# Two fifths of the attention units form their exponent in a PSUM bank instead of on VectorE

## The chip, the cores and the metric

The kernel runs on one core of one Trainium2 chip. The metric is the device time of one execution in microseconds, the median of several runs. The engines are TensorE (PE in the profile, its weight loads PEld), VectorE (DVE), ScalarE (ACT), GpSimd (POOL) and the queue of SyncE (SP). All of them work at the same time and wait for each other on semaphores.

## What is computed

A graph network with two parts on 6250 nodes of 128 features and 200000 edges sorted by their target. The first part (an edge network with a segment maximum) is not touched. The second is two layers of graph attention:

```python
def _gat_conv(x, W, att_src, att_dst, bias, src, dst, n_nodes):
    h = x @ W
    a_src = h @ att_src
    a_dst = h @ att_dst
    e = a_src[src] + a_dst[dst]
    e = jnp.where(e > 0, e, NEG_SLOPE * e)      # NEG_SLOPE = 0.2
    m = jax.ops.segment_max(e, dst, num_segments=n_nodes)
    ex = jnp.exp(e - m[dst])
    denom = jax.ops.segment_sum(ex, dst, num_segments=n_nodes)
    alpha = ex / denom[dst]
    out = jax.ops.segment_sum(alpha[:, None] * h[src], dst, num_segments=n_nodes)
    return out + bias
```

Both layers are followed by a relu, and each part by a residual and a layer norm.

## The kernel before

The attention of a layer is not done edge by edge. The targets are cut into 62 tiles of 128 rows, and eight tiles make a "super" (seven supers of eight tiles, an eighth of six). The 6250 sources are 49 blocks of 128. A **unit** is one super against one source block, so a layer has 8 x 49 = 392 units, and `u` runs over them, `i, h = divmod(u, 49)`. For a unit, the matrix of all exponents of 128 sources (partitions) against 1024 targets (columns) is formed densely, multiplied by the number of edges between each pair (a table of 8-bit counts that was written to memory earlier), and multiplied with the 128 x 129 table of projected rows of this source block (the last column is ones, and gives the denominator).

With a source's score s and a target's score d and maximum m, the exponential wanted is exp(max(s + d, 0.2 (s + d)) - m). Before the loop of a super, TensorE and ScalarE spread the two target rows x = d - m and y = 0.2 d - m over all partitions (`spread_round`, L1688, and `copy_round`, L829: two rounds that find the targets' places, two for x and two for y, six in all). Then each unit takes:

- ScalarE, `exponents` (L839): E = exp(x + s) at L846 and F = exp(y + 0.2 s) at L849, two passes over 1024 columns.
- VectorE, `weigh` (L1360): max(E, F) at L1364. Then `mask` (L1366): min with a cap, times the counts, at L1375. Two passes over 1024 columns.
- TensorE, `add_unit` (L1707): eight f32 matmuls of 128 x 129 at L1714, one for each tile, that add to eight sums in PSUM. The trace shows every f32 matmul as two records. The sums of a super lie in three of six banks, those of the next super in the other three.

E has three buffers, F two, the masked matrix `a_ring` three. While a super runs, the eight sums of the super before it are flushed, one in every five units: TensorE spreads the tile's targets (`spread_target`, L1513 through a helper), VectorE makes two 128 x 128 masks (L1385, L1388), ScalarE copies the sum (`copy_sums`, L855), TensorE adds rows of equal target (L1727, L1730), ScalarE copies the result (`copy_runs`, L862) and GpSimd stores it. The rounds of the next super are run in between too. Every engine's order is written out by hand; the places of the rounds and of the flush come from the numbers in L124 and L125, and `ACT_AHEAD` and `DVE_AHEAD` say how many units later in their own order ScalarE and VectorE do their part.

## Time and profile before

| | us |
|---|---|
| median of 3 runs | 5444.97 |
| lowest and highest | 5435.86, 5446.95 |
| the profiled execution | 5443.9 |
| its span in the trace | 5442.6 |
| attention loop of layer 0, first mask to last | 3131.6 to 4055.1 |
| attention loop of layer 1, first mask to last | 4442.9 to 5366.5 |

The trace has one row for each instruction; its views group them by line, by stretch of time, or list them in order. An engine's "busy" time counts overlapping records once. The recorded duration of one instruction is longer than the distance to the next one's start when instructions overlap in the engine's pipeline, so the distance of starts says what an instruction takes of its engine.

### The profile page before, as it was taken

The page shows a single profiled execution, that of the slowest core. Times are in us where ns is not written, and L with a number is a line of the kernel's source. Part 1 is how long each engine was busy: PE and PEld are TensorE (multiplying, and loading weights), DVE is VectorE, ACT ScalarE, POOL GpSimd, SP SyncE. Part 2 cuts the span into 40 slices and gives each one's busy share as a digit, 9 for nine tenths or more (in the row PEclk, how much of TensorE's full clock was granted, in tenths as well). Part 3 has the DMA queues.
Part 4 walks back from the last instruction along what each step waited for, and adds up shares of the span by engine and source line. Part 5 has one row for each costly group of instructions (what it writes and reads, how often), then busy time and mean ns, then how long its engine had stood idle before and what let it go on. Part 6 is the DMA issues. An engine that isn't in the chain of part 4 may idle for free.

```text
span 5442.6 us, 98620 instructions
## 1 busy us (share of the span) xinstructions
PE 4292.8 (79%) x35974; PEld 3738.9 (69%) x35974; DVE 3983.7 (73%) x6059; ACT 2783.5 (51%) x3925; POOL 2191.9 (40%) x2116
## 2 busy tenths in 40 slices
PE   4388888888888888888649488888878948888884
PEld 2267776666666677677537388888876738888884
DVE  3266666666666666666548399999986849999997
ACT  1033333333333333333320099999972039999996
POOL 4777777676676667667520300011120030011111
PEclk9688888898888988888869799999999969999997
DMA  4367666666666666666727312222225712122221
GB/s 138 108 182 201 183 195 187 187 192 183 187 187 186 184 192 188 183 190 187 187 66 242 107 49 59 60 67 63 62 58 147 233 41 58 59 63 63 62 65 47
DMA packets 774548, 721.12 MB, mean 132 GB/s; under 512 B 106780, under 2 KB 642388, under 8 KB 774221
## 3 DMA queue, kind: packets, MB, share of 16 engines
q10 hardware_dynamic: 383570, 310.71, 21.0%
q1 hardware_dynamic: 322714, 271.27, 16.9%
q0 software_dynamic: 67936, 135.03, 8.4%
q8 instruction: 174, 2.85, 0.2%
q14 instruction: 154, 1.25, 0.1%
HBM read 539.16 MB, written 177.56 MB: 132 GB/s over the span
## 4 chain that ended last, share of the span: by engine, by line
PE 35%; DVE 24%; issue 21%; another core or an unknown queue 8%; ACT 6%; ACTq 2%; DMA 2%; POOL 1%; SPq 0%; DVEq 0%; POOLq 0%
DVE ring_b L1375 14%; PE ps L1583 12%; DVE work L1364 6%; PE ps L1546 5%; PE ps L1556 5%; PE ps L1545 3%; PE ps L1566 3%; ACT work L849 2%; ACT ring_a L753 1%; ACT work L846 1%; PE ps L1714 1%; DMA work<-low_rows 1%; DVE tab_flat L1143 1%; PE ps L1663 1%
## 5 line engine op out<-in xcount | busy, mean ns | idle before, releaser
L589 POOL DMA_INDIRECT ring_a<-Q_table,late x1563 | 1671.9, 1070 | 783.7 <-issue 409.4
L1714 PE MATMUL ps<-tab_flat,ring_b 128*128 128x129 f32 x12152 | 1496.1, 281 | 82.0 <-DVE ring_b L1375 79.4
L1714 PEld LDWEIGHTS ps<-tab_flat,ring_b 128*128 128x128 f32 x12152 | 1433.1, 196 | 123.9 <-DVE ring_b L1375 121.8
L1583 PEld LDWEIGHTS ps<-work,tab_flat 128*128 128x128 bf16 x7936 | 785.4, 143 | 491.8 <-issue 472.2
L1583 PE MATMUL ps<-work,tab_flat 128*128 128x49 bf16 x7936 | 900.5, 273 | 229.0 <-issue 127.8
L1364 DVE TENSOR_TENSOR work<-work 128x1024 f32<-128x1024 f32 (+1 forms) x784 | 931.4, 1188 | 112.8 <-ACT work L849 109.2
L1116 DVE TENSOR_TENSOR_SCAN work<-ring_b,work,ps 128x512 f32<-128x512 bf16 x391 | 498.5, 1275 | 692.6 <-remote 311.7
L846 ACT ACTIVATE work<-work,scores 128x1024 f32<-128x1024 f32 (+1 forms) x784 | 879.6, 1122 | 135.9 <-DVE ring_b L1375 110.9
L1375 DVE SCALAR_TENSOR_TENSOR ring_b<-work,ring_a 128x1024 f32<-128x1024 f32 (+1 forms) x784 | 929.2, 1185 | 3.4 <-PE ps L1714 2.8
L753 ACT ACTIVATE ring_a<-ps 128x490 uint8<-128x490 f32 x806 | 467.2, 593 | 899.9 <-remote 414.2
L849 ACT ACTIVATE work<-work,slope_src 128x1024 f32<-128x1024 f32 (+1 forms) x784 | 868.0, 1107 | 0.0
L1143 DVE TENSOR_TENSOR tab_flat<-digit_of,ring_b 128x1280 bf16<-128x1280 bf16 x806 | 647.0, 803 | 200.7 <-PE ps L1583 107.9
L646 POOL DMA_DIRECT2D run_rows<-ring_b x124 | 67.7, 546 | 1673.4 <-ACT ring_b L862 1649.3
L1546 PE MATMUL ps<-work 128*128 128x128 f32 x3126 | 634.6, 304 | 14.2 <-issue 13.3
L1545 PE MATMUL ps<-ident,ring_a 128*128 128x128 f32 x1563 | 478.4, 306 | 198.3 <-issue 118.6
L1546 PEld LDWEIGHTS ps<-work 128*128 128x128 f32 x3126 | 555.6, 221 | 15.6 <-issue 14.9
L701 ACT ACTIVATE work<-ps 128x512 f32<-128x512 f32 x392 | 234.7, 599 | 586.8 <-PE ps L1546 233.5
L1556 PE MATMUL ps<-work,W 128*128 128x512 f32 (+1 forms) x784 | 470.1, 682 | 30.6 <-issue 17.8
L1545 PEld LDWEIGHTS ps<-ident,ring_a 128*128 128x128 f32 x1563 | 250.0, 160 | 219.5 <-issue 136.0
L837 ACT ACTIVATE work<-ps 128x512 f32<-128x512 f32 x64 | 36.1, 564 | 591.1 <-issue 263.7
L638 POOL DMA_INDIRECT node_tops<-run_tops,end_i x98 | 92.4, 943 | 605.2 <-DMA run_tops<-late 576.0
L1145 DVE TENSOR_TENSOR work<-column_of,ring_b 128x490 bf16<-128x490 bf16 x806 | 326.0, 404 | 0.0
(262 smaller groups left out, 4589.7 us busy)
## 6 DMA issues: line engine op xcount, KB each, us to landing
work<-low_rows SPq DMA_DIRECT2D x312, 320.0 KB, 4.3
ring_b<-rank_rows ACTq DMA_DIRECT2D x194, 512.0 KB
run_max<-tab_flat ACTq DMA_DIRECT2D x194, 512.0 KB
ring_a<-counts SPq DMA_DIRECT2D x98, 896.0 KB, 5.0
work<-P_compact SPq DMA_DIRECT2D x787, 64.0 KB
work<-P_compact ACTq DMA_DIRECT2D x776, 64.0 KB
counts<-ring_a ACTq DMA_DIRECT2D x62, 784.0 KB
ring_a<-Q_table,late POOLq DMA_INDIRECT x1563
```

Of the source, the lines that this page charges most:

```text
L589: pool.indirect_dma_start(out=q_ring[:, g % RING, j - j0, :], out_offset=None, in_=Q_table, in_offset=bass.IndirectOffsetOnAxis(ap=srcT_i[ ...
L753: scalar.activation(count_tile[:, tau % 2, :, r0:r1], bank[:, 0:(r1 - r0) * NB].rearrange("p (r h) -> p h r", h=NB), ACT.Copy).then_inc(ba ...
L846: scalar.activation(e_ring[:, u % 3, 0:n], x_rows[:, i % 2, 0:n], ACT.Exp, bias=scores[:, h, 0:1])
L849: scalar.activation(f_ring[:, u % 2, 0:n], y_rows[:, i % 2, 0:n], ACT.Exp, bias=slope_src[:, h:h + 1]).then_inc(exped, 1)
L1143: vector.tensor_tensor(hot_rows[:, slot, :, 0:r1 - r0], digit_of[:, :, 0:r1 - r0], low_key[:, tau % 2, r0:r1].unsqueeze(1).to_broadcast([P ...
L1364: vector.tensor_tensor(e_ring[:, u % 3, 0:n], e_ring[:, u % 3, 0:n], f_ring[:, u % 2, 0:n], ALU.max).then_inc(weighed, 1)
L1375: vector.scalar_tensor_tensor(out=a_ring[:, u % RINGA, 0:n].rearrange("p (k e) -> p k e", e=P), in0=e_ring[:, u % 3, 0:n].rearrange("p (k ...
L1545: tensor.matmul(piece, lhsT=q_ring[:, g % RING, a + c, :], rhs=ident[:, :], start=True, stop=False, is_transpose=True)
L1546: m = tensor.matmul(piece, lhsT=w_ring[:, g % RING, a + c, :], rhs=onto[:, i % 3, c * P:(c + 1) * P], start=False, stop=True)
L1556: tensor.matmul(ps[2 + b][:, 0:n * P], lhsT=weights["W3"][:, :], rhs=m1T[:, b, 0:n * P], start=True, stop=True).then_inc(multiplied, 1)
L1583: m = tensor.matmul(bank[:, k * NB:(k + 1) * NB], lhsT=hot_rows[:, hot_slot[b], :, k], rhs=hot_cols[:, hot_slot[b], :, k], start=True, sto ...
L1714: m = tensor.matmul(sums_of(tau), lhsT=a_ring[:, u % RINGA, (tau - a) * P:(tau - a + 1) * P], rhs=tab[:, h, 0:F + 1], start=(h == 0 and (t ...
```

## The change

It touches the attention loops alone (and joins three semaphores of the kernel's first microseconds into one, with the same points of waiting).

The exponent is now formed before the exponential, with one exponential for a unit instead of two: max(x + s, y + 0.2 s) = max(x + 0.8 s, y) + 0.2 s. There are two ways to it:

- Three units in five (h mod 5 is 0, 2 or 4): VectorE forms max(x + 0.8 s, y) in one pass of `weigh` (new L1468), and ScalarE takes one exponential of it in place (L883).
- Two units in five (h mod 5 is 1 or 3; 20 of a super's 49): ScalarE writes relu((x - y) + 0.8 s) into PSUM bank 5, 512 columns at a time (`begin_bank`, L893). TensorE adds y to it with one matmul (`add_to_bank`, L1843: a weight block of ones with three rows, against three bf16 rows whose sum is y), and ScalarE takes the exponential from the bank (L901). There is one such bank, so the halves of all banked units go through it one after the other.

`mask` and `add_unit` stay as they are. For y as three bf16 rows there are two more rounds in each super (eight instead of six, L1817 for their matmuls, which have 3 weight columns), a few small VectorE instructions (`split_window`) and one pass x - y (`split_rows`, L1457). E has four buffers now. As bank 5 is taken, the sums rotate through banks 0 to 4: the third bank of a super is the first of the super before, so the three sums in that bank are copied out right after the super's end (at h = 1 of the next), and the first unit of the next super waits for them ahead of its seventh tile. The copied sums have three buffers instead of two.

```diff
-    REST_AT, REST_XY_AT = 14, 16
-    XY_AT, XY_STEP, FLUSH_AT, FLUSH_STEP, ACT_AHEAD, DVE_AHEAD = 4, 4, 2, 5, 6, 3
+    ROUNDS_X, COPIES_X, BANKS, ZBANK, PARTS = 8, 6, 5, 5, 3
+    REST_AT, REST_XY_AT, SPREAD_AT = 14, 18, 46
+    XY_AT, XY_STEP, FLUSH_AT, FLUSH_STEP, ACT_AHEAD, DVE_AHEAD = 4, 3, 2, 5, 3, 2
...
+        y_parts = [pair[0:PARTS, 0, 0:FD], digit_a[0:PARTS, 0:FD]]
...
-            bank = PER * (at % 2) + j // PER
+            bank = (PER * at + j // PER) % BANKS
...
+        def in_bank(u):
+            return u % NB % 5 in (1, 3)
...
                 def exponents(u):
-                    if h == 0:
-                        scalar.wait_ge(window_copied, 4 * (layer * NS + i + 1))
-                    if layer or u >= 3:
-                        scalar.wait_ge(masked, unit0 + max(u - 2, 0))
-                    scalar.activation(e_ring[:, u % 3, 0:n], x_rows[:, i % 2, 0:n], ACT.Exp, bias=scores[:, h, 0:1])
-                    if u >= 2:
-                        scalar.wait_ge(weighed, unit0 + u - 1)
-                    scalar.activation(f_ring[:, u % 2, 0:n], y_rows[:, i % 2, 0:n], ACT.Exp, bias=slope_src[:, h:h + 1]).then_inc(exped, 1)
+                    scalar.wait_ge(weighed, layer * NC + direct_until(u + 1))
+                    scalar.activation(e_slot(u)[:, 0:n], e_slot(u)[:, 0:n], ACT.Exp, bias=slope_src[:, h:h + 1]).then_inc(exped, 1)
+
+                def begin_bank(u, half):
+                    columns, n, turns = z_half(u, half)
+                    if half == 0:
+                        scalar.wait_ge(window_split, 2 * (layer * NS + i) + 2)
+                    scalar.wait_ge(bank_turned, layer * TURNS + turns)
...
+                    scalar.activation(ps[ZBANK][:, 0:n], r_rows[:, i % 2, columns], ACT.Relu, bias=steep_src[:, h:h + 1]).then_inc(bank_turned, 1)
+
+                def exponents_of_bank(u, half):
+                    columns, n, turns = z_half(u, half)
+                    if half == 0 and (layer or u >= 4):
+                        scalar.wait_ge(masked, unit0 + max(u - 3, 0))
+                    scalar.wait_ge(bank_turned, layer * TURNS + turns + 2)
+                    one = scalar.activation(e_slot(u)[:, columns], ps[ZBANK][:, 0:n], ACT.Exp, bias=slope_src[:, h:h + 1])
+                    one.then_inc(exped if half else bank_turned, 1)
...
                 for u in range(UNITS):
                     i, h = divmod(u, NB)
-                    exponents(u)
+                    if u + 2 < UNITS and in_bank(u + 2):
+                        begin_bank(u + 2, 0)
+                    if not in_bank(u):
+                        exponents(u)
+                    if u + 2 < UNITS and in_bank(u + 2):
+                        exponents_of_bank(u + 2, 0)
+                        begin_bank(u + 2, 1)
+                    if u + 1 < UNITS and in_bank(u + 1):
+                        exponents_of_bank(u + 1, 1)
+                    if i and h == 1:
+                        for tau in range(supers[i - 1][0], supers[i - 1][0] + PER):
+                            copy_sums(tau)
...
                 def weigh(u):
-                    vector.wait_ge(exped, unit0 + u + 1)
-                    vector.tensor_tensor(e_ring[:, u % 3, 0:n], e_ring[:, u % 3, 0:n], f_ring[:, u % 2, 0:n], ALU.max).then_inc(weighed, 1)
+                    if in_bank(u):
+                        return
+                    vector.scalar_tensor_tensor(out=e_slot(u)[:, 0:n], in0=x_rows[:, i % 2, 0:n], scalar=steep_src[:, h:h + 1],
+                                                in1=y_rows[:, i % 2, 0:n], op0=ALU.add, op1=ALU.max).then_inc(weighed, 1)
...
                 for u in range(UNITS):
-                    if u + 1 < UNITS:
-                        weigh(u + 1)
+                    if u + 2 < UNITS:
+                        weigh(u + 2)
                     mask(u)
...
                 def add_unit(u):
                     for tau in range(a, e):
+                        if h == 0 and i and tau - a == 2 * PER:
+                            tensor.wait_ge(sums_copied, tile0 + supers[i - 1][0] + PER)
...
+                def add_to_bank(u, half):
+                    columns, n, turns = z_half(u, half)
+                    tensor.wait_ge(bank_turned, layer * TURNS + turns + 1)
+                    tensor.matmul(ps[ZBANK][:, 0:n], lhsT=ones_b[:, :], rhs=y_parts[i % 2][:, columns], start=False, stop=True,
+                                  skip_group_check=True).then_inc(bank_turned, 1)
...
                 for u in range(UNITS):
                     add_unit(u)
+                    if u + 4 < UNITS and in_bank(u + 4):
+                        add_to_bank(u + 4, 0)
+                    if u + 3 < UNITS and in_bank(u + 3):
+                        add_to_bank(u + 3, 1)
```

How this stands on TensorE near the start of layer 0's loop. Before, from the first unit to the second round of the next super (`ps` are PSUM banks, `ring_b` holds the masked matrix, `v_target` the places of the targets):

```order
L1714 MATMUL ps<-tab_flat,ring_b 128x129 x128
L1683 MATMUL ps<-ident,sides 41x128 x2
L1714 MATMUL ps<-tab_flat,ring_b 128x129 x8
L1513 MATMUL ps<-ident,v_target 128x128 x4
L1714 MATMUL ps<-tab_flat,ring_b 128x129 x32
```

Now, from the last round of the first super on:

```order
L1820 MATMUL ps<-ring_b,windows 128x128 x16
L1817 MATMUL ps<-ring_b,part_f 3x128 x8
L1865 MATMUL ps<-pair,ones_b 128x512
L1843 MATMUL ps<-pair,ones_b 128x512 x3
L1833 MATMUL ps<-tab_flat,ring_b 128x129 x8
L1843 MATMUL ps<-pair,ones_b 128x512
L1833 MATMUL ps<-tab_flat,ring_b 128x129 x16
L1843 MATMUL ps<-pair,ones_b 128x512
```

Between the units' eight matmuls stand single matmuls of 512 columns with `ones_b` as weights, four in every five units; x16 is two units with none between them.

On ScalarE, in the middle of a super of layer 0, before (one unit and the copy of a flushed tile):

```order
L846 ACTIVATE work<-work,scores 128x1024
L849 ACTIVATE work<-work,slope_src 128x1024
L862 ACTIVATE ring_b<-ps 128x129
L846 ACTIVATE work<-work,scores 128x1024
L849 ACTIVATE work<-work,slope_src 128x1024
```

Now, for about five units:

```order
L918 ACTIVATE ring_b<-ps 128x129
L893 ACTIVATE ps<-work,steep_src 128x512
L883 ACTIVATE work<-work,slope_src 128x1024
L901 ACTIVATE work<-ps,slope_src 128x512
L893 ACTIVATE ps<-work,steep_src 128x512
L883 ACTIVATE ring_b<-ring_b,slope_src 128x1024
L901 ACTIVATE work<-ps,slope_src 128x512
L893 ACTIVATE ps<-work,steep_src 128x512
L901 ACTIVATE work<-ps,slope_src 128x512
L893 ACTIVATE ps<-work,steep_src 128x512
```

In place of two passes of 1024 columns for each unit there is one (L883) for a direct unit, and for a banked one two writes into PSUM (L893) and two reads of it (L901), each of 512 columns; between L893 and the L901 that follows it in the bank's turn, TensorE's matmul must have run.

On VectorE, in the middle of a super, before:

```order
L1375 SCALAR_TENSOR_TENSOR ring_b<-work,ring_a 128x1024
L1364 TENSOR_TENSOR work<-work 128x1024
L1375 SCALAR_TENSOR_TENSOR ring_b<-work,ring_a 128x1024
L1385 SCALAR_TENSOR_TENSOR ring_b<-ps,v_target,tri 128x128
L1388 SCALAR_TENSOR_TENSOR ring_b<-ps,v_target,last_col 128x128
```

Now:

```order
L1480 SCALAR_TENSOR_TENSOR ring_b<-ring_b,ring_a 128x1024
L1457 TENSOR_TENSOR work<-work 128x1024
L1468 SCALAR_TENSOR_TENSOR work<-work,steep_src 128x1024
L1480 SCALAR_TENSOR_TENSOR ring_b<-work,ring_a 128x1024 x2
L1468 SCALAR_TENSOR_TENSOR work<-work,steep_src 128x1024
L1480 SCALAR_TENSOR_TENSOR ring_b<-work,ring_a 128x1024
```

Each mask (L1375, now L1480) had a pass of 1024 columns ahead of it; now two masks in five have none. L1457 is the pass x - y, once in a super.

## Rows read from the trace of the kernel before

**Rows 1.** The page's first part: busy us of each engine, share of the span, instructions.
```profile
PE 4292.8 (79%) x35974; PEld 3738.9 (69%) x35974; DVE 3983.7 (73%) x6059; ACT 2783.5 (51%) x3925; POOL 2191.9 (40%) x2116
```

**Rows 2.** Stretches of the two attention loops: first seven supers, then the eighth, of each layer.
```profile
core 0: us, PE busy (x) PEld busy (x) DVE busy (x) ACT busy (x) POOL busy (x), PEclk, DMA share, GB/s
3131.60:3964.10 832.50, 738.34 (x6090) 712.48 (x6091) 829.43 (x844) 770.78 (x811) 71.71 (x79) 0.97 0.21 60
3964.10:4056.00 91.90, 78.39 (x632) 74.79 (x631) 89.66 (x113) 83.04 (x110) 21.18 (x20) 0.96 0.18 52
4442.90:5276.10 833.20, 733.12 (x6090) 706.80 (x6091) 829.25 (x845) 770.84 (x811) 73.67 (x80) 0.98 0.21 60
5276.10:5366.50 90.40, 76.03 (x624) 72.42 (x622) 88.62 (x113) 82.98 (x110) 19.97 (x18) 0.98 0.18 52
```

**Rows 3.** Groups by line in one super, 3368.1 to 3487.4 us (busy, mean ns, idle before).
```profile
L1714 PE MATMUL ps<-tab_flat,ring_b 128*128 128x129 f32 x786 | 96.2, 281 | 1.8 <-DVE ring_b L1375 1.7
...
L1364 DVE TENSOR_TENSOR work<-work 128x1024 f32<-128x1024 f32 x50 | 61.1, 1221 | 0.2 <-ACT work L849 0.2
L1375 DVE SCALAR_TENSOR_TENSOR ring_b<-work,ring_a 128x1024 f32<-128x1024 f32 x49 | 59.7, 1219 | 0.2 <-PE ps L1714 0.2
...
L849 ACT ACTIVATE work<-work,slope_src 128x1024 f32<-128x1024 f32 x49 | 55.6, 1134 | 0.0
L1513 PE MATMUL ps<-ident,v_target 128*128 128x128 f32 x32 | 6.2, 308 | 11.9 <-ACT ring_b L862 11.9
...
L1703 PE MATMUL ps<-ring_b,windows 128*128 128x128 f32 x32 | 4.2, 275 | 0.0
...
L1385 DVE SCALAR_TENSOR_TENSOR ring_b<-ps,v_target,tri 128x128 f32<-128x128 f32 x8 | 2.8, 346 | 0.0
...
L837 ACT ACTIVATE work<-ps 128x512 f32<-128x512 f32 x4 | 2.3, 574 | 0.0
```

**Rows 4.** Timeline of VectorE, then ScalarE, at 3699 us (start, us, instruction).
```profile
3699.43 1.23 DVE L1364 TENSOR_TENSOR work<-work 128x1024 f32<-128x1024 f32 x1
3700.58 1.22 DVE L1375 SCALAR_TENSOR_TENSOR ring_b<-work,ring_a 128x1024 f32<-128x1024 f32 x1
...
3699.49 1.15 ACT L846 ACTIVATE work<-work,scores 128x1024 f32<-128x1024 f32 x1
3700.54 1.14 ACT L849 ACTIVATE work<-work,slope_src 128x1024 f32<-128x1024 f32 x1
```

**Rows 5.** Timeline of TensorE at 3800 us.
```profile
3799.97 5.52 PE L1714 MATMUL ps<-tab_flat,ring_b 128*128 128x129 f32 x48
```

**Rows 6.** Groups by line and shape, ScalarE, the eighth super of layer 0.
```profile
L849 ACT ACTIVATE work<-work,slope_src 128x768 f32<-128x768 f32 x47 | 43.3, 921 | 0.0
```

**Rows 7.** Timeline of TensorE at 2961 us: the 32-row matmul L1658 and its neighbours.
```profile
2960.95 0.22 PE L1664 MATMUL ps<-src_low_b,work 128*128 128x49 bf16 x1
2961.11 0.36 PE L1658 MATMUL ps<-digit_coef,work 32*128 32x490 bf16 x1
2961.41 0.22 PE L1663 MATMUL ps<-src_high_b,work 128*128 128x49 bf16 x1
2961.45 0.22 PE L1664 MATMUL ps<-src_low_b,work 128*128 128x49 bf16 x1
```

**Rows 8.** Timeline of TensorE at 4480 us: restart after a wait, and L1683.
```profile
4480.02 2.05 PE L1714 MATMUL ps<-tab_flat,ring_b 128*128 128x129 f32 x16 [1.50 <-DVE ring_b L1375]
4481.91 0.38 PE L1683 MATMUL ps<-ident,sides 128*41 128x128 f32 x2
```

**Rows 9.** Timeline of ScalarE at the start of layer 1's loop.
```profile
4436.80 0.60 ACT L837 ACTIVATE work<-ps 128x512 f32<-128x512 f32 x1 [2.16 <-PE ps L1703]
4437.43 1.15 ACT L846 ACTIVATE work<-work,scores 128x1024 f32<-128x1024 f32 x1
```

**Rows 10.** Lines L846 and L811 of ScalarE (times: min/median/max ns; first and last start).
```profile
L846 ACT ACT_TABLE_LOAD  x1: 1283/1283/1283, 3124.9 to 3124.9; - x1
...
L811 ACT ACTIVATE ring_b<-ps x28: 468/531/597, 2733.8 to 4133.5; 128x512 f32<-128x512 f32 x14, 128x384 f32<-128x384 f32 x14
```

More of the change, by code:

```diff
@@ L278, in sums_of, with banked_until, direct_until, summed @@
             at, j = divmod(tau, TILES)
-            bank = PER * (at % 2) + j // PER
+            bank = (PER * at + j // PER) % BANKS
             return ps[bank][:, (j % PER) * (F + 1):(j % PER + 1) * (F + 1)]
+        def in_bank(u):
+            return u % NB % 5 in (1, 3)
+        def banked_until(u):
+            return sum(in_bank(x) for x in range(u))
+        NZ = banked_until(UNITS)
+        NC = UNITS - NZ
+        TURNS = 5 * NZ + 1
+        def direct_until(u):
+            return u - banked_until(u)
+        def summed(layer, units):
+            return layer * (UNITS + NS) + units + units // NB
+        def z_half(u, half):
+            i, h = divmod(u, NB)
+            n = (supers[i][1] - supers[i][0]) * P
+            return slice(half * 512, min(half * 512 + 512, n)), min(512, n - half * 512), 1 + 5 * banked_until(u) + 3 * half
         def rounds_of(sb_at):
             n = supers[sb_at][1] - supers[sb_at][0]
-            return [(what, a, min(a + 4, n)) for what in ("target", 0, 1) for a in (0, 4)]
+            return [(what, a, min(a + 4, n)) for what in ("target", 0, 1, "parts") for a in (0, 4)]
         assert all(e - a > 4 for a, e in supers)
-        ROUNDS_X = 6
         def flushed(h, ahead):
@@ L873, in scalar_program @@
                         copy_runs((i - 1) * TILES + flushed(h, ACT_AHEAD + 3))
-                    if i and flushed(h, ACT_AHEAD - 1) is not None:
+                    if i and flushed(h, ACT_AHEAD - 1) is not None and flushed(h, ACT_AHEAD - 1) >= PER:
                         copy_sums((i - 1) * TILES + flushed(h, ACT_AHEAD - 1))
@@ L1358, in window_hots, with split_window @@
                     one.then_inc(window_hot_made, 1)
+                def split_window(i):
+                    first, n = supers[i][0], supers[i][1] - supers[i][0]
+                    column = windows[:, first:first + n, 1]
+                    vector.wait_ge(windows_landed[i], 16 * n * (layer + 1))
+                    if layer or i:
+                        vector.wait_ge(window_spread, (layer * NS + i) * ROUNDS_X)
+                    for a in range(PARTS):
+                        rest = part_rest[:, a - 1, 0:n] if a else column
+                        vector.tensor_copy(part_b[:, a, 0:n], rest).then_inc(dve.up(), 1)
+                        vector.wait_ge(dve.sem, dve.n)
+                        one = vector.tensor_copy(part_f[:, 0:n, a], part_b[:, a, 0:n])
+                        if a + 1 < PARTS:
+                            vector.tensor_tensor(part_rest[:, a, 0:n], rest, part_b[:, a, 0:n], ALU.subtract).then_inc(dve.up(), 1)
+                            vector.wait_ge(dve.sem, dve.n)
+                    one.then_inc(window_split, 1)
@@ L1701, in spread_round @@
                             m = spread(v["target"][:, first + j:first + j + 1], piece)
+                        elif what == "parts":
+                            m = tensor.matmul(piece[0:PARTS, :], lhsT=part_f[:, j, :],
+                                              rhs=window_hot[:, j, :], start=True, stop=True)
                         else:
@@ L1735, in tensor_program @@
                     spread_round(0, k)
+                tensor.wait_ge(window_split, 2 * layer * NS + 2)
+                tensor.matmul(ps[ZBANK][:, :], lhsT=ones_b[:, :], rhs=y_parts[0][:, 0:512], start=True, stop=True,
+                              skip_group_check=True).then_inc(bank_turned, 1)
+                for u in range(1, 4):
+                    if in_bank(u):
+                        add_to_bank(u, 0)
+                        if u < 3:
+                            add_to_bank(u, 1)
                 for u in range(UNITS):
```

105 lines of the change are left out of this document (76 added, 29 removed).

## The prediction, made before the changed kernel was run

> **What bounds the kernel now.** I read four views. The busy shares of the whole page [rows 1] say little, since stages with different limits are averaged: VectorE 73%, TensorE 79%. So I looked at the attention loops alone, by stretches [rows 2]: in the first seven supers of layer 0 (832.5 us) VectorE is busy for 829.4 us, ScalarE for 770.8, TensorE for 738.3; layer 1 is the same, 833.2 us. Then one super by lines [rows 3]: in its 119.3 us VectorE has 49 masks and as many maxima with next to no idle time before them (0.2 us each), while ScalarE stood idle for it and TensorE waited 1.8 us for masks and 11.9 us for a copy of ScalarE. VectorE is the bound. Last the timeline [rows 4]: two full passes of VectorE start 1.15 us apart (recorded as 1.22, since they overlap), so a unit costs it some 2.28 us; 49 units are 111.7 us and the small masks of the flush and of the rounds (346 ns in the mean at L1385 [rows 3]) fill the rest. The change attacks this, so the question is what is late next.
>
> **TensorE's own work in a super.** The bound after VectorE is read from a place where TensorE waits for nobody: 48 records take 5.52 us [rows 5]; less the 0.275 us of the last, over 47 distances, one record is 0.1116 us and a unit (16 records) 1.79 us. A super of before has 784 records of L1714 (the view shows 786, two of them cut at its edges), 32 of L1513 and 32 of L1703 [rows 3], and 32 of L1727 and L1730 (two matmuls for each of eight tiles): 880 x 0.1116 = 98.2 us of 119.3. So the room that VectorE leaves is 21 us a super, before anything is added to TensorE.
>
> **What the change adds to TensorE.** Two rounds for the bf16 rows: 16 records, 1.8 us, and 0.2 us for going to 3 weight columns and back. And 40 matmuls L1843 (two for each of 20 banked units). The sum hangs on their price, which I bound from both sides. *Columns alone:* a record of L1714 is two passes of 129 columns in 0.1116 us, 0.433 ns a column, so 512 columns of bf16 in one pass are 0.22 us. *With what lies around them:* the nearest row is L1658, the only matmul of the trace that uses 32 rows of the array, as L1843 will with its three, and has 490 columns [rows 7]. The next matmul, of 128 rows, starts 0.30 us after it, where 490 columns are 0.21: 0.09 us is lost in going back, its weights being loaded only then. Here the next is an f32 matmul, and its weight load in the open has a price too: after a wait 16 records take 2.05 us where 15 x 0.1116 + 0.275 = 1.95 would do [rows 8], so 0.10 us. With 22 more columns that is 0.31 + 0.10 = 0.41 us for a matmul L1843, if going in is free. Ahead of L1658 the distance is 0.16 us where 0.04 is usual [rows 7], but a semaphore wait stands there as well; L1683, which uses all rows and fewer columns, went in for nothing (it starts 1.89 us after a unit's start, 16 records and the 0.10 of the restart [rows 8]). If going in costs what coming back does, the price is 0.50. I take 0.45, halfway, since no row decides this, and keep 0.41 and 0.50 as its near ends and 0.22 as the far one.
>
> The Trainium skill, "TensorEngine Tiling (Array Packing)", section Key Properties, says that a change of tiling mode, as against one of tile, drains TensorE. That speaks against this change, whose 40 matmuls in a super make 80 such changes; of L1658 it holds on the way back. By the rule taken in both directions the matmul would be at 0.50, and without it at 0.22.
>
> **The sum for TensorE.** A full super: 98.2 + 2.0 + 40 x 0.45 = 118.2 us (116.6 at 0.41, 120.2 at 0.50, 109.0 at 0.22). I add 1.0 us of waits. Over half of it is one place: the seventh tile of a super's first unit waits for three copies of ScalarE, which follow a write into the bank; by the chain below they end some 2.3 us after the bank matmul ahead of that unit started, and TensorE is there at 1.75. Seven supers, the first without a flush (48 records, 5.4 us): 7 x 119.2 - 5.4 = 829.0 us against 832.9 before, the mean of 832.5 and 833.2 [rows 2]. The eighth has six tiles: 588 + 48 records, 71.0 us, 20 matmuls of 512 and 20 of 256 columns (0.11 less), 15.8, and 0.5 of waits: 87.3 against 91.0 and 90.4 (up to the last mask; the stretches of [rows 2] end a little later). So a layer gains 3.9 + 3.4 = 7.3 us.
>
> **VectorE** falls well below: 49 masks and 29 maxima, 78 x 1.14 = 88.9 us, one pass x - y 1.1, the flush's 16 masks of 128 columns at most 5.5 [rows 3], the rounds' eight of the same size 2.8, some 1.0 for the small splitting: 99 us of 118. The new maximum with its scalar operand is costed as the old (L1364 and L1375 are 1221 and 1219 ns in the mean [rows 3], a two-input and a three-input form).
>
> **ScalarE.** A direct unit: one pass, 1.05 us [rows 4]. A banked half: a read of 512 columns of PSUM, 0.57 (L837 [rows 3]), and a write from SBUF, which I take from L849: 1134 ns at 1024 columns and 921 at 768 [rows 3, 6], 0.21 for 256 columns, so 0.71 at 512. Per super 29 x 1.05 + 40 x 1.28 + 6 x 0.57 + 16 x 0.26 = 89 us, below TensorE. Its relu and exponential alternate 40 times a super; the table of functions was loaded once, at 3124.9, and not again though L811 ran relu in between, until 4133.5 [rows 10], so I cost the alternation at nothing. More delicate is the **chain through the one bank**: bank matmul, exponential, next relu, next bank matmul: 0.37 (0.36 for L1658 [rows 7]) + 0.57 + 0.71 and three hand-overs of some 0.05, 1.8 us. TensorE's next bank matmul comes a unit later, 1.79 + 0.45 = 2.24. The chain is covered with 0.4 us to spare.
>
> **Start of a layer.** Two more rounds ahead of the first unit: a round is a wait of 2.16 and a copy of 0.60 [rows 9], so 5.5 us. From the last copy to the first mask it was 6.1 us (4436.80 to 4442.9); now copy 0.60, x - y 1.22, relu 0.71, matmul 0.45, exponential 0.57, relu 0.65, exponential 1.15 and hand-overs, 5.5. So 5 us later a layer. The end of a layer (flush of the eighth super) keeps its chain, and I cost it at nothing. The joined semaphores wait at the same points: nothing.
>
> **Sum.** 5443.9 (the profiled execution; its span is 5442.6, the median of the runs 5444.97, all within 0.05%) - 2 x 7.3 + 2 x 5 = **5439 us**. At 0.41 for the bank matmul it is 5413, at 0.50 it is 5471. VectorE's gain of 20 us a super is real and is eaten, since TensorE has to do 20 us more.
>
> **Rivals.**
>
> *A gain: the 32-row matmul costs its columns alone.* TensorE then needs 109.0 a super; seven take 764.6 with the waits, the eighth 78.1: 81 us less a layer, 5443.9 - 162 + 10 = **5292**. For it: in the f32 stream a record leaves the weight loads time, which L1658's dense neighbours don't. Against it: the 0.09 us behind L1658, whose follower needed weights for all rows just as here.
>
> *Slower: ScalarE's chain has no room.* If a write into PSUM or the hand-overs take 0.4 us more than I took, the chain passes 2.2 us, and from there each of ScalarE's other copies (16 of 0.26 and six of 0.57 us, 7.6 us a super) that falls into it is a wait of TensorE. With half of them: 3.8 x 16 = 61 us, **5500**. For it: strict turns, one bank, no second buffer. Against it: 0.4 us of slack, and direct units' exponentials are placed beside the matmul.
>
> *Slower: the clock.* The granted clock in the loops is 0.97 and 0.98 [rows 2]: 6% of the time at 1.2 GHz of 2.4. While VectorE was the bound that cost nothing; if it stays so while TensorE is the bound, 3% of 118 us are lost, 3.5 x 16 = 56 us, **5495**. Against it: the long waits for the flush's copy, 11.9 us a super [rows 3], are what TensorE did before it fell, and ScalarE now makes that copy three units earlier.
>
> *The change doesn't do what it says* (VectorE remains the bound): its 99 us would have to be 20% off; I give that no more than 1 in 100 and leave it in the others.
>
> **How the numbers follow.** Forecast, TensorE bound with a bank matmul of 0.41 to 0.50: 57 in 100, 5413 to 5471. Columns alone: 17. Chain of ScalarE: 18. Clock: 8. A measurement of this kernel can tell about 0.2%, 11 us, from no change, so "same" is 5434 to 5456. Of the forecast's 58 us of width 21 lie below that, 22 within, 15 above: 0.21, 0.22 and 0.14 of the chance. Faster: 0.21 + 0.17 = 0.38; same 0.22; slower 0.14 + 0.26 = 0.40. The range leaves out the bulk of the first rival and the tail above: 5370 (a bank matmul of about 0.34) to 5515. The likeliest case alone would be 5413 to 5471.
>
> **What would show it.** TensorE's idle time in a super falls from some 14 us to 1 or 2, VectorE's busy share to about 85%, masks wait for TensorE's buffers; the row behind L1843 starts 0.31 us after it and its second record 0.21 after the first; the granted clock is 1.0 in the loops; a super takes 119 us. Wrong in the price: a super of 109 or of 123 us with TensorE still busy throughout. Wrong in the bound: TensorE waiting at L1843 for L893, or L1833 for masks.

## The result: about one per cent slower, and the profile after

The changed kernel takes **5504.69 us** (median of 4 runs, 5502.56 to 5508.45) against 5445.96 for the kernel before (4 runs, 5435.86 to 5456.11): the ratio is 1.0098, with a 95% interval of 1.0077 to 1.0119 (the quotient of the two medians is 1.0108; the recorded ratios here differ from such quotients by up to 0.12%). The time is inside the range of the prediction, but the forecast was 5439 us, a time that could not be told from no change. The profiled execution took 5503.19 us, with a span of 5501.9.

First the page: busy time of each engine, the chain that ended last by engine, and the groups around the bank (busy, mean ns | idle before). They answer to [rows 1] and [rows 3].

```profile
PE 4534.4 (82%) x36864; PEld 3798.5 (69%) x36864; DVE 3699.2 (67%) x5886; ACT 2462.9 (45%) x4133; POOL 2168.9 (39%) x2116
...
PE 65%; issue 13%; another core or an unknown queue 7%; ACT 5%; DVE 4%; ACTq 2%; POOL 1%; DMA 1%; SPq 0%; DVEq 0%; POOLq 0%
...
L1833 PE MATMUL ps<-tab_flat,ring_b 128*128 128x129 f32 x12152 | 1510.7, 279 | 8.5 <-ACT ring_b L911 7.0
...
L901 ACT ACTIVATE work<-ps,slope_src 128x512 f32<-128x512 f32 x480 | 320.9, 668 | 326.5 <-PE ps L1843 320.4
```

Then the same four stretches as [rows 2]: from the first mask of the loop to the first of the eighth super, and the eighth super, of each layer.

```profile
core 0: us, PE busy (x) PEld busy (x) DVE busy (x) ACT busy (x) POOL busy (x), PEclk, DMA share, GB/s
3154.00:4001.70 847.70, 841.28 (x6473) 736.56 (x6473) 701.59 (x766) 625.06 (x902) 65.67 (x83) 1.00 0.21 59
4001.70:4092.40 90.70, 89.96 (x680) 78.01 (x680) 74.06 (x92) 68.86 (x121) 14.40 (x15) 1.00 0.17 50
4488.40:5336.00 847.60, 841.46 (x6473) 736.70 (x6474) 701.72 (x766) 625.19 (x903) 66.71 (x83) 1.00 0.21 59
5336.00:5426.60 90.60, 89.86 (x677) 77.84 (x678) 73.96 (x92) 68.86 (x121) 14.80 (x16) 1.00 0.17 51
```

Seven supers took 832.5 us and take 847.7. VectorE is busy for 701.6 us instead of 829.4 and ScalarE for 625.1 instead of 770.8: the load left them as meant. TensorE is busy for 841.3 of 847.7 us. The bound has moved to TensorE, and TensorE has more to do than VectorE had.

One full super, 3394.4 to 3516.2 us, by groups (the same columns as [rows 3]). A super is now 121.8 us from mask to mask, where it was 119.3.

```profile
L1833 PE MATMUL ps<-tab_flat,ring_b 128*128 128x129 f32 x785 | 97.0, 278 | 0.6 <-ACT ring_b L911 0.6
...
L1480 DVE SCALAR_TENSOR_TENSOR ring_b<-work,ring_a 128x1024 f32<-128x1024 f32 x37 | 44.5, 1221 | 10.8 <-issue 9.0 <-ACT work L883 1.7
L893 ACT ACTIVATE ps<-work,steep_src 128x512 f32<-128x512 f32 x40 | 27.7, 691 | 1.8
L1468 DVE SCALAR_TENSOR_TENSOR work<-work,steep_src 128x1024 f32<-128x1024 f32 x21 | 26.8, 1277 | 0.0
...
L901 ACT ACTIVATE work<-ps,slope_src 128x512 f32<-128x512 f32 x31 | 21.2, 683 | 23.7 <-PE ps L1843 23.6
...
L1843 PE MATMUL ps<-pair,ones_b 3*128 3x512 bf16 x38 | 14.6, 385 | 0.2 <-ACT ps L893 0.2
```

TensorE waits for almost nothing (0.6 and 0.2 us), while ScalarE waits 23.7 and the masks of VectorE 10.8 us in these groups alone (each has a smaller group on another buffer). No wait accounts for the 121.8 us. The price lies between TensorE's instructions, where the idle column shows little, since recorded ends are modelled. It is read from the starts: TensorE's records, then its weight loads, around one bank matmul.

```profile
3621.28 0.61 PE L1833 MATMUL ps<-tab_flat,ring_b 128*128 128x129 f32 x4
3621.83 0.39 PE L1843 MATMUL ps<-digit_a,ones_b 3*128 3x512 bf16 x1
3622.14 0.49 PE L1855 MATMUL ps<-ring_b 128*128 128x129 f32 x2
3622.47 0.28 PE L1858 MATMUL ps<-ring_b 128*128 128x129 f32 x1
...
3621.29 0.41 PEld L1833 LDWEIGHTS ps<-tab_flat,ring_b 128*128 128x128 f32 x3
3621.82 0.09 PEld L1843 LDWEIGHTS ps<-digit_a,ones_b 3*128 3x128 bf16 x1
3622.14 0.30 PEld L1855 LDWEIGHTS ps<-ring_b 128*128 128x128 f32 x2 [0.23 <-issue]
```

The four L1833 start at 3621.28, .39, .50 and .62, and L1843 at .83: 0.207 us after the last of them, where 0.112 is the distance in the stream. The record behind L1843 starts 0.315 us after it, and the one behind that 0.214 later, again in place of 0.112. Both weight loads start with their matmuls, to 0.01 us, and don't run ahead under the matmul before. Each of these distances is the same to 3 ns in at least 190 of the 200 bank matmuls of five supers. So a bank matmul costs 0.207 + 0.315 + 0.214 - 2 x 0.1116 = **0.513 us**: 0.22 for its columns, 0.095 for going in, 0.10 for coming back, 0.10 for the f32 weights loaded in the open. Forty of them are 20.5 us a super.

### The profile page after: what moved, and what is told of

Read it like the earlier page. It is cut to its first block, busy times and chain, and to the rows that moved or that the text cites. A ratio compares the mean times of both kernels' runs of the same rounds, so it can differ in the third digit from the quotient of the medians.

```text
span 5501.9 us, 101128 instructions
## 1 busy us (share of the span) xinstructions
PE 4534.4 (82%) x36864; PEld 3798.5 (69%) x36864; DVE 3699.2 (67%) x5886; ACT 2462.9 (45%) x4133; POOL 2168.9 (39%) x2116
## 4 chain that ended last, share of the span: by engine, by line
PE 65%; issue 13%; another core or an unknown queue 7%; ACT 5%; DVE 4%; ACTq 2%; POOL 1%; DMA 1%; SPq 0%; DVEq 0%; POOLq 0%
PE ps L1833 24%; PE ps L1695 12%; PE ps L1658 5%; PE ps L1668 5%; PE ps L1843 4%; PE ps L1657 3%; PE ps L1678 2%; PE ps L1625 1%; DVE tab_flat L1214 1%; ACT ring_a L788 1%; PE ps L1775 1%; PE ps L1820 1%; PE ps L1855 1%; PE ps L1776 1%
## 5 line engine op out<-in xcount | busy, mean ns | idle before, releaser
L1833 PE MATMUL ps<-tab_flat,ring_b 128*128 128x129 f32 x12152 | 1510.7, 279 | 8.5 <-ACT ring_b L911 7.0
L1833 PEld LDWEIGHTS ps<-tab_flat,ring_b 128*128 128x128 f32 x12152 | 1413.1, 192 | 93.1 <-issue 70.9
L1480 DVE SCALAR_TENSOR_TENSOR ring_b<-work,ring_a 128x1024 f32<-128x1024 f32 (+1 forms) x588 | 686.9, 1188 | 211.2 <-issue 142.7
L1658 PE MATMUL ps<-work 128*128 128x128 f32 x3126 | 628.9, 302 | 17.4 <-issue 16.3
L1658 PEld LDWEIGHTS ps<-work 128*128 128x128 f32 x3126 | 552.3, 220 | 22.8 <-issue 22.2
L736 ACT ACTIVATE work<-ps 128x512 f32<-128x512 f32 x392 | 234.4, 598 | 595.5 <-PE ps L1658 330.9
L901 ACT ACTIVATE work<-ps,slope_src 128x512 f32<-128x512 f32 x480 | 320.9, 668 | 326.5 <-PE ps L1843 320.4
L893 ACT ACTIVATE ps<-work,steep_src 128x512 f32<-128x512 f32 (+1 forms) x640 | 434.0, 678 | 35.6 <-PE ps L1865 4.0
L1468 DVE SCALAR_TENSOR_TENSOR work<-work,steep_src 128x1024 f32<-128x1024 f32 (+1 forms) x348 | 433.6, 1246 | 0.0
L883 ACT ACTIVATE work<-work,slope_src 128x1024 f32<-128x1024 f32 (+1 forms) x348 | 386.3, 1110 | 0.0
```

The source lines that it names most:

```text
L893: scalar.activation(ps[ZBANK][:, 0:n], r_rows[:, i % 2, columns], ACT.Relu, bias=steep_src[:, h:h + 1]).then_inc(bank_turned, 1)
L1468: vector.scalar_tensor_tensor(out=e_slot(u)[:, 0:n], in0=x_rows[:, i % 2, 0:n], scalar=steep_src[:, h:h + 1], in1=y_rows[:, i % 2, 0:n], o ...
L1480: vector.scalar_tensor_tensor(out=a_ring[:, u % RINGA, 0:n].rearrange("p (k e) -> p k e", e=P), in0=e_slot(u)[:, 0:n].rearrange("p (k e) - ...
L1658: m = tensor.matmul(piece, lhsT=w_ring[:, g % RING, a + c, :], rhs=onto[:, i % 3, c * P:(c + 1) * P], start=False, stop=True)
L1833: m = tensor.matmul(sums_of(tau), lhsT=a_ring[:, u % RINGA, (tau - a) * P:(tau - a + 1) * P], rhs=tab[:, h, 0:F + 1], start=(h == 0 and (t ...
```

## The experiments

All are versions of the changed kernel, but for two of the kernel before. Ratios are against runs of the kernel before on the same chip (13 runs on each of two chips: median 5451.03 us for all rows at two in five, one in five with 32 rows, no unit, and the memory run; 5457.89 for the others). "A super" is the usual length of the third to the sixth of layer 0, from first mask to first mask.

**All rows of the array for the bank matmul.** The weights get 128 rows, ones in three and zeros in the rest. The sum is the same, and TensorE needn't change to fewer rows. The copy that fills `y_parts` (not shown) still writes three rows.

```diff
-        ones_b = sb("ones_b", [PARTS, P], BF16)
+        ones_b = sb("ones_b", [P, P], BF16)
-        y_parts = [pair[0:PARTS, 0, 0:FD], digit_a[0:PARTS, 0:FD]]
+        y_parts = [pair[:, 0, 0:FD], digit_a[:, 0:FD]]
-                    vector.memset(ones_b[:, :], 1.0).then_inc(dve.up(), 1)
+                    vector.memset(ones_b[:, :], 0.0).then_inc(dve.up(), 1)
+                    vector.wait_ge(dve.sem, dve.n)
+                    vector.memset(ones_b[0:PARTS, :], 1.0).then_inc(dve.up(), 1)
...
```

> The changed kernel with the bank matmul on all 128 rows of the array: the weights are three rows of ones and 125 rows of zeros, so the result is the same, and no matmul of the loop's banked units uses 32 rows. Theory (the price is that of going into and out of 32 rows, 0.51 us a matmul in the changed kernel's trace, of which 0.22 are columns): a super falls from 121.8 to 110 us (98.2 + 2.0 + 40 x 0.22 + 1.0), the eighth from 89 to 77.5, 16 x 11.7 = 187 us less: 5318 us, clearly faster than the kernel before. Rival (what costs is the one bank's strict turns between ScalarE and TensorE, or the new rotation of sums): those are unchanged, so the super stays above 119 us and the time above 5460. Rival (VectorE or ScalarE comes next much earlier than I counted): a super of 115, 5395.

Measured: 5380.06 us, ratio 0.9858 (0.9815 to 0.9901), faster than the kernel before, but not the 5318 expected. A super is 113.8 us, not 110. TensorE and its weight loads around one bank matmul, and four groups of the super from 3372.4 to 3486.2:

```profile
3508.79 0.72 PE L1835 MATMUL ps<-tab_flat,ring_b 128*128 128x129 f32 x5
3509.35 0.38 PE L1845 MATMUL ps<-digit_a,ones_b 128*128 128x512 bf16 x1
3509.57 0.27 PE L1835 MATMUL ps<-tab_flat,ring_b 128*128 128x129 f32 x1
...
3509.24 0.10 PEld L1845 LDWEIGHTS ps<-digit_a,ones_b 128*128 128x128 bf16 x1
3509.35 0.63 PEld L1835 LDWEIGHTS ps<-tab_flat,ring_b 128*128 128x128 f32 x4
```
```profile
L1835 PE MATMUL ps<-tab_flat,ring_b 128*128 128x129 f32 x786 | 95.4, 276 | 0.8 <-ACT ring_b L911 0.8
...
L893 ACT ACTIVATE ps<-work,steep_src 128x512 f32<-128x512 f32 x40 | 27.7, 692 | 1.8
...
L901 ACT ACTIVATE work<-ps,slope_src 128x512 f32<-128x512 f32 x32 | 21.8, 682 | 18.3 <-PE ps L1845 18.3
...
L1845 PE MATMUL ps<-pair,ones_b 128*128 128x512 bf16 x38 | 14.5, 381 | 1.2 <-ACT ps L893 1.0
```

The same matmul now has its weights loaded 0.11 us ahead, while the record before it runs, and the next f32 weights are loaded under it. It follows the record before it by 0.112 us, the next one follows it by 0.216, and then come 0.110: 0.215 us where nothing waits. This settles the price: **0.30 of the 0.513 us belong to the change to 32 rows and back.** Eight us a super came back, four less than 40 x 0.30. Most of the rest went to a wait that the long price had covered: TensorE now meets the bank up to 0.7 us too early (L1845 waits for L893). Of ScalarE and then TensorE, same kernel:

```profile
3533.30 1.15 ACT L883 ACTIVATE ring_b<-ring_b,slope_src 128x1024 f32<-128x1024 f32 x1
3534.33 0.68 ACT L901 ACTIVATE work<-ps,slope_src 128x512 f32<-128x512 f32 x1
3535.13 0.69 ACT L893 ACTIVATE ps<-work,steep_src 128x512 f32<-128x512 f32 x1
...
3535.88 0.39 PE L1845 MATMUL ps<-digit_a,ones_b 128*128 128x512 bf16 x1 [0.57 <-ACT ps L893]
```

The bank matmul before had started at 3533.06, but ScalarE was in a direct unit's exponential (L883) until 3534.33, so that the bank was filled again only at 3535.8. Over five supers the bank matmuls start 2.8 us a super later than 0.112 us behind the record ahead (0.2 in the change). Of the 45 that start late 40 follow an exponential of the bank that started right behind such an L883. That the order on ScalarE causes the waits is read from these rows; no run tested it.

**The change's matmul twice.** Ahead of every bank matmul goes a second one with the same rows and weights of zero (`none_b`, which is made beside `ones_b`, not shown).

```diff
+                    tensor.matmul(ps[ZBANK][:, 0:n], lhsT=none_b[:, :], rhs=y_parts[i % 2][:, columns], start=False, stop=True,
+                                  skip_group_check=True)
                     tensor.matmul(ps[ZBANK][:, 0:n], lhsT=ones_b[:, :], rhs=y_parts[i % 2][:, columns], start=False, stop=True,
                                   skip_group_check=True).then_inc(bank_turned, 1)
```

> The changed kernel with a second 32-row matmul right ahead of every bank matmul, with weights of zero (so the result is the same) and the same 512 columns. Theory (of a bank matmul's 0.51 us, 0.30 is going into and out of 32 rows, paid once for a group, and 0.22 columns): each second matmul costs 0.22, 40 of them 8.6 us: a super of 130.5, and 5504.7 + 14 x 8.6 + 2 x 6.5 = 5638 us. Rival (a matmul with three rows costs 0.51 us wherever it stands): 20.5 us a super, 142, and 5820 us.

Measured: 5627.89 us, ratio 1.0307 (1.0282 to 1.0332). A super is 130.2 us (130.5 expected), 8.4 more than in the change: 0.21 for each added matmul.

```profile
3502.95 0.39 PE L1834 MATMUL ps<-tab_flat,ring_b 128*128 128x129 f32 x2
3503.27 0.39 PE L1844 MATMUL ps<-pair,none_b 3*128 3x512 bf16 x1
3503.50 0.37 PE L1846 MATMUL ps<-pair,ones_b 3*128 3x512 bf16 x1
3503.80 0.38 PE L1834 MATMUL ps<-tab_flat,ring_b 128*128 128x129 f32 x1
```

A 3-row matmul behind another costs its columns, as one of 128 rows among its like does. What costs is the transition, and two in a row pay it once. The first run took the transitions away, this one kept them and doubled the rest, and both put them at 0.30 us a pair.

**One unit in five through the bank,** with 32 rows, and again with all rows. All else is the change's.

```diff
-            return u % NB % 5 in (1, 3)
+            return u % NB % 5 == 1
```

> The changed kernel with one unit in five banked (h mod 5 is 1) instead of two: 20 bank matmuls a super instead of 40, and 39 maxima on VectorE instead of 29. Theory (price of 0.51 us a matmul on TensorE): TensorE 98.2 + 2.0 + 20 x 0.51 + 1.0 = 111.4 us a super, VectorE 88 x 1.14 + 10.4 = 110.7, so 112 to 114 with some friction: 16 x 9 us less than the change, 5360 us, faster than the kernel before. Rival (the bank's turns or the rotation cost, not the matmuls): half or none of the 21 us that the super spends above TensorE's own work comes back only if turns are the cause; with the rotation as cause the super stays at 120 and the time at 5480.

> The full-row bank matmul with one unit in five banked (10 of 49). It differs from the 32-row version of the same share by the matmul's rows alone. Theory: with one in five VectorE is the bound (49 x 1.14 + 39 x 1.19 + 8.5 = 110.8 us and some idle time), so the cheaper matmul brings little: a super of 112 to 115 against 115.0, 5370 to 5400 us, where the same edit at two in five brought 8 us a super. Rival (the rows cost as much anywhere, also off the bound): 20 x 0.3 = 6 us a super, 109 us and 5300.

Measured: with 32 rows 5401.18 us, ratio 0.9897 (0.9852 to 0.9942), a super 115.0, both above what was expected; with all rows 5364.01, 0.9831 (0.9815 to 0.9847), a super 113.3, the super as expected and the time 6 us under. The price with 32 rows is 0.513 again, so TensorE is 10.3 us lighter than in the change, but only 6.8 us arrive: with 39 direct units VectorE is nearly full. In the super from 3378.2 to 3493.2 of the 32-row run it is busy for 111.58 of 115.00 us, and TensorE waits 2.5 us for its masks; with all rows TensorE waits 3.8 us for them. That fits the 1.7 us that all rows bring here, against 8.0 above.

```profile
3378.20:3493.20 115.00, 112.51 (x917) 103.37 (x916) 111.58 (x122) 75.01 (x102) 4.32 (x8) 1.00 0.21 62
```

**No unit through the bank.** VectorE forms every exponent; the change's new order, its buffers and added rounds stay.

```diff
-            return u % NB % 5 in (1, 3)
+            return False
-                    if u == 0:
+                    if u == 0 and in_bank(1):
```

> The changed kernel with no banked unit at all: VectorE forms all exponents (49 masks and 49 maxima a super as before), ScalarE one exponential a unit, and the rotation through five banks, the two added rounds, their splitting and the pass x - y stay. Theory: VectorE is the bound as before, 119.3 us plus the pass x - y 1.1 and the splitting 1: 121.4 us a super, and the start of a layer 5 us later: 5443.9 + 16 x 2.1 + 10 = 5488 us. If the rotation of the sums cost more than 1 us a super it would show here, over 123 us. Rival (ScalarE's second exponential was part of the bound): a super below 118.

Measured: 5509.21 us, ratio 1.0101 (1.0054 to 1.0148). A super is 122.8 us (121.4 expected), with VectorE busy throughout (122.6 us) and TensorE waiting 13.5 us for masks:

```profile
L1833 PE MATMUL ps<-tab_flat,ring_b 128*128 128x129 f32 x786 | 99.0, 280 | 13.8 <-DVE ring_b L1480 13.5
...
3390.49 1.28 DVE L1468 SCALAR_TENSOR_TENSOR ring_b<-work,steep_src 128x1024 f32<-128x1024 f32 x1
3391.69 1.22 DVE L1480 SCALAR_TENSOR_TENSOR ring_b<-work,ring_a 128x1024 f32<-128x1024 f32 x1
3392.82 1.28 DVE L1468 SCALAR_TENSOR_TENSOR work<-work,steep_src 128x1024 f32<-128x1024 f32 x1
```

The new maximum, with its operand for each row, takes 1.19 to 1.20 us from start to start, where the mask takes 1.13: 49 x 0.05 = 2.5 us a super. The x - y pass takes 1.1 and the small splitting 1.3, while the masks take 1.5 less than in the kernel before (55.6 against 57.1 over 49): together 3.4 of the 3.5 us over the kernel before. So the rotation of the sums through five banks costs nothing that shows. From here the banked units bring the change 1.0 us a super: they take 20 units off VectorE and put as much on TensorE.

**Three units in ten, all rows:** the version between.

```diff
-            return u % NB % 5 in (1, 3)
+            return u % NB % 10 in (1, 4, 7)
```

(with the edit of the first experiment)

> The full-row bank matmul with three units in ten banked (h mod 10 is 1, 4 or 7; 15 of 49) instead of two in five. Theory (with full rows, what is left above TensorE's own work in a super of 113.8 us is the one bank's turns with ScalarE, 40 of them): 30 turns instead of 40, spaced more widely, and TensorE 98.2 + 2.0 + 30 x 0.22 = 106.7, VectorE 49 x 1.14 + 34 x 1.19 + 8.5 = 104.8: a super of 108 to 110 us, 16 x 4.5 us less than with two in five, 5310 us. Rival (VectorE is already the bound there, as its five further maxima would show): a super of 113.8 or more, 5380 or above.

Measured: **5345.33 us, ratio 0.9789 (0.9770 to 0.9809)**, faster than both kernels and than every other version. A super is 111.6 us, the loops 861.8 instead of 923.5. The 108 to 110 us and 5310 that were expected were missed.

```profile
3153.70:4015.40 861.70, 842.43 (x7052) 803.03 (x7053) 813.48 (x898) 629.11 (x903) 92.51 (x98) 1.00 0.22 63
```

TensorE is busy for 98% and VectorE for 94% of it. TensorE's own work is 98.2 + 2.0 + 30 x 0.215 = 106.7 us a super, so at most 5 us are left for a better order, and neither engine can take much work from the other.

**The kernel before with the change's memory, and once more as it was.** The change is 59 us slower, but its loops only 27; part of the rest lay ahead of the attention, where nobody touched the code. The first run gives the kernel before the new SBUF tensors, unused, so that what follows them lies where it does in the change. The second is the kernel before.

```diff
+        ones_b = sb("ones_b", [3, P], BF16)
+        part_b, part_f, part_rest = sb("part_b", [P, 3, TILES], BF16), sb("part_f", [P, TILES, 3]), sb("part_rest", [P, 2, TILES])
-        slope_src = sb("slope_src", [P, NB])
+        slope_src, steep_src = sb("slope_src", [P, NB]), sb("steep_src", [P, NB])
```

> The kernel before with the change's added SBUF tensors allocated at the same places and never used. In the trace of the changed kernel the edge network's stage, whose code is the same, ends 16.4 us later than before (it had lost 1.8 us by 150 us). If the places of tensors in SBUF are the cause, this kernel's stage ends some 15 us later too and it takes 5460 us; if not, it takes the time before, 5445, and its stage ends at 2690 as before. If two executions of the same stage differ by that much anyway, the stage may end anywhere between, without a difference in the medians.

> The kernel before, unchanged, for a second trace of it. The edge network's stage, whose code no kernel of this study changes, ended at 2705.0 us in the first trace of before, 2721.4 in that of the change, and 2704.5 to 2718.9 in the others. Theory (its length differs from execution to execution, whatever the kernel): here it may end anywhere between 2700 and 2725, and the two attention loops take 923.5 us each, within 1. Rival (it is a property of each program): 2705 within 2 us, as in the first trace.

Measured: 5458.46 us, ratio 1.0005 (0.9984 to 1.0026), and 5452.18 us, 0.9993 (0.9974 to 1.0013): no difference from the kernel before. (The 2690 us in the first expectation should be 2705, as in the second.) The last instruction of the edge network, a small fill, shows how long the stages ahead of the attention took. Its row in the change, in the kernel before run again, with the memory alone, and in the version without banked units (the form ends with first and last start):

```profile
L1305 DVE MEMSET tab_flat<- x1: 99/99/99, 2721.3 to 2721.3; 128x49 f32 x1
```
```profile
L1234 DVE MEMSET tab_flat<- x1: 99/99/99, 2712.9 to 2712.9; 128x49 f32 x1
```
```profile
L1236 DVE MEMSET tab_flat<- x1: 99/99/99, 2718.8 to 2718.8; 128x49 f32 x1
```
```profile
L1305 DVE MEMSET tab_flat<- x1: 99/99/99, 2704.4 to 2704.4; 128x49 f32 x1
```

In the profiled execution of the kernel before it was at 2704.9. The same program reached it at 2704.9 and at 2712.9, and the change's own code, without its banked units, at 2704.4. One program moved by 8 us between two executions, and all ten traces lie between 2704.4 and 2721.3 (seven of them with the change's code, at 2715 in the mean; three with the code before, at 2712). So neither the memory nor the new code decides this point. Most or all of the 16.4 us by which the change's trace was late here are not the change's; the trace that the prediction started from was an early one.

## Why the prediction was wrong

The profiled execution took 5503.19 us where 5439 was forecast, 64 more. By the prediction's own steps:

**TensorE's own work, right.** 98.2 us of stream and 2.0 of new rounds, with the 20.5 of the bank and some 1.0 of waits and restarts, are 121.7; a super measured 121.8. The bound had been named rightly, and TensorE's idle time is 0.9 us a super, as foreseen ((847.7 - 841.3) / 7).

**The price of a bank matmul, the step that failed.** The prediction had 0.31 us behind it (measured 0.315), 0.10 for the f32 weights (0.10), and nothing to 0.095 for going in. "If going in costs what coming back does, the price is 0.50. I take 0.45, halfway, since no row decides this, ..." Going in does cost the same, and the price was 0.513. The Trainium skill's rule that a change of tiling mode drains TensorE ("TensorEngine Tiling (Array Packing)", Key Properties) holds here in both directions, and the sum by it, 5471, was the better one. The 0.063 us missing are 2.5 us in each of the 16 supers: 40 us in all. The row against it, L1683 with 41 weight columns going in for nothing, keeps all rows, and was no neighbour. The row for it stood in the trace of the kernel before: all 314 matmuls L1658, with their 32 rows, start at least 0.154 us after the record ahead of them, where 0.04 is usual [rows 7]. A wait can explain one such distance, but hardly a smallest one of 0.154, met 36 times within 6 ns: going in cost 0.11 there. The rule "halfway, since no row decides" put the forecast in a band of 22 us called the same, while the sum at 0.50 was already outside it.

**First and last supers.** The first was to take 113.8 us and took 119.2 (119.3 in layer 1): 2.5 by the price, and most likely the rest by the clock, which the step had left out.

```profile
3154.00:3161.80 7.80, 6.48 (x26) 5.39 (x27) 6.77 (x6) 5.06 (x8) 0.00 (x0) 0.50 0.00 0
3154.00:3273.20 119.20, 117.40 (x878) 102.00 (x879) 98.04 (x104) 87.05 (x116) 0.00 (x0) 0.97 0.19 50
3394.70:3516.50 121.80, 121.08 (x938) 106.15 (x938) 100.80 (x111) 89.98 (x133) 4.32 (x8) 1.00 0.20 58
```

The loop's first 7.8 us ran at a granted clock of 0.50, the 1.2 GHz of the two levels, after a stretch in which TensorE mostly waited; that is half of 7.8 us of TensorE's work, some 3.9 us, at most. In the kernel before the first super had 0.97 too, but there TensorE had room. The seventh took 119.6 us, only 0.4 more than forecast: the 2.5 of the price are in it too, but its rounds serve a super of six tiles, which are 16 records (1.8 us) fewer than the forecast gave it. The eighth took 89.0 instead of 87.3. A layer's loop was to be 7.3 us shorter and is 13.3 us longer (936.8 against 923.5): 20.6 us off, in two layers 41.

**VectorE and ScalarE, right.** 99 us of VectorE a super (100.8 busy, the records' overlap counted once, the new maximum 1.19 and not 1.14), 89 of ScalarE (89.3). A write into the bank takes 0.69 us (0.71 was the estimate), a read with the exponential 0.68 (0.57 was taken from a plain copy). Relu and exponential alternate without a load of the table: the trace has one for the loops, as before.

**The chain through the bank, held by accident.** From bank matmul to exponential it is 0.48 us, to the relu's start 0.72, to the next bank matmul 0.75 at the least: 1.95 us, not 1.8. The change's turns are 2.30 us apart because the price is high, so TensorE waited 0.2 us a super there. At the price of the all-row version the turns are 2.0 us apart and the chain shows, as the first experiment did. The rival "ScalarE's chain has no room" was wrong of this change and right of its better version. That its 5500 us, and the 5495 of the clock, lie next to the measured time is chance: neither was the cause.

**Start of a layer.** 5 us each were forecast; from the last matmul of the stage before (L1672, now L1784) to the first mask it is 7.4 us more in layer 0 and 3.6 in layer 1, 11 for 10. Over all traces, three with the code before and seven with the changed code, the means are 5.5 and 6.2 us more. A single pair of traces says little, since in both layers of both kernels some of ScalarE's copies lie 6 to 21 us apart there, where 2.8 is the least:

```profile
3106.72 0.60 ACT L877 ACTIVATE work<-ps 128x512 f32<-128x512 f32 x1 [262.02 <-PE ps L1820]
3122.42 0.60 ACT L877 ACTIVATE work<-ps 128x512 f32<-128x512 f32 x1 [15.10 <-remote]
3139.92 0.60 ACT L877 ACTIVATE work<-ps 128x512 f32<-128x512 f32 x1 [16.90 <-remote]
3142.68 0.60 ACT L877 ACTIVATE work<-ps 128x512 f32<-128x512 f32 x1 [2.17 <-PE ps L1820]
```

Why is open: the releaser of most is not in the trace, and no run went after it.

**The other rivals.** *Columns alone* (5292) is what all rows give, 0.215 us a matmul; it was a rival of the wrong kernel. *The clock* fell away as a rival: the granted clock is 1.00 in both loops but for the start of the first super. TensorE no longer waits 11.9 us a super for the flush's copy [rows 3], up to 3.6 us at a time. The run without banked units fits: TensorE idles 13.8 us a super there too, but at most 1.8 at a time, and its clock is 1.00.

**The sum as it should have been.** 5443.9 + 2 x 13.3 in the loops + 11 at the starts is 5481.5. The trace of the change has 22 us more. Of these 16.4 came in the stages ahead of the attention, whose length moves between executions of one program. Another 6.2 came between the last mask of layer 0 and the last L1784 (L1672 before): 0.9 in the flush of the eighth super, which the prediction cost at nothing, and the rest in stages behind it that nobody touched. This stretch took 299.5, 301.1 and 303.6 us in the three traces of the code before and 299.0 to 310.9, 305.9 in the mean, in the seven of the changed code. So the change may well have a part in it; no run separates that. What is shown of the change itself is about 38 us, 0.7%; the means over all traces, with this stretch, give 26.6 + 11.7 + 4.5 = 43. Against the larger sets of runs of the kernel before, with medians of 5451 to 5458, the change is 47 to 54 us slower, not 59. That stages ahead of the loops can shift the end by 10 us and more was no part of the prediction, which took "same" as 11 us to either side.

## What to carry to other kernels

- A matmul of 3 rows between matmuls of 128 costs 0.095 us going in and 0.20 coming back to f32; with 128 rows of weights, 125 of them zeros, the same matmul costs 0.215 us and the two transitions nothing. A second 3-row matmul behind the first costs 0.21.
- Going to 3 weight *columns* with all rows (the new rounds, L1817) costs as much as going to 3 rows. In the change this is hidden: L1817 starts 0.315 us after a 3-row bank matmul, like every other follower, so one transition serves both. But behind a bank matmul with all rows it starts after 0.309 us where others take 0.216, in all ten cases of five supers (below, L1819), and in the run without banked units 0.205 us after an f32 record where 0.112 is usual, again in all ten. Going back to 128 columns costs 0.09 (the next record after 0.200 us) and 0.10 for the weights behind it. Going to 41 columns costs nothing (L1683, 0.111 us).

```profile
3315.18 0.38 PE L1845 MATMUL ps<-digit_a,ones_b 128*128 128x512 bf16 x1
3315.49 0.38 PE L1819 MATMUL ps<-ring_b,part_f 128*3 128x128 f32 x2
```

- On VectorE the maximum with an added value for each row takes 1.19 to 1.20 us from start to start at 1024 columns of f32; the plain one took 1.14 in the median of five supers (1.15 in [rows 4]), and the mask, of the same instruction kind, takes 1.13.
- On ScalarE an exponential that reads 512 columns of PSUM takes 0.68 us, a copy 0.58 to 0.60.
- Untouched stages of one program, on one core, ended 8 us apart in two executions (2704.9 and 2712.9), and up to 17 us apart among the ten traces, whose programs share this code.
